# One embedding field fewer looked up on TensorE, and VectorE's operations cut in halves until the gate

### What does this kernel compute?

```python
xe = emb[x + OFFSETS[None, :]]                      # (512, 39, 16)
z = jnp.max(xe, axis=2)
a = relu(relu(z @ sen_w1.T + sen_b1) @ sen_w2.T + sen_b2)
x_sen = a[:, :, None] * xe
def bilinear_all(v, W):
    proj = jnp.einsum('bfe,de->bfd', v, W)
    return (proj[:, I_IDX] * v[:, J_IDX]).reshape(B, -1)   # 741 pairs x 16
h = jnp.concatenate([bilinear_all(xe, Wb1), bilinear_all(x_sen, Wb2)], axis=1)
for w, b, g, be in layers:                          # 23712 -> 400 -> 400 -> 400
    h = relu(bn(h @ w.T + b, g, be))
return h @ mw3.T + mb3
```

### What was edited?

17 fields are looked up instead of 18, so the ninth group has one field and field 17 (in block 2) is gathered: 88 indirect DMAs instead of 84, and 28 instead of 24 before block 2 is whole, 60 instead of 56 before block 3 is whole. For steps 4 to 16 of branch 0, each of VectorE's three operations of a step (feat, w_lo, feat_lo) is issued as two, of tiles 0 and 1 and of the rest; the semaphore is raised by the second.

```diff
-PICKED = 18
+PICKED = 17
...
-GROUPS = [(a, a + GROUP) for a in range(0, PICKED, GROUP)]
+GROUPS = [(a, min(a + GROUP, PICKED)) for a in range(0, PICKED, GROUP)]
...
-            def product(br, kind, J, s, T, R, from_chip):
+            def product(br, kind, J, s, T, R, from_chip, parts):
...
+                for a, b in parts:
+                    dst = feat[0:R, s, a:b, :]
...
+                        first = proj_t[:, br, a:b, :]
+                        second = emb_t[:, J % 2, :].unsqueeze(1) if from_chip else opB[:, s, 0:1, :]
+                        second = second.to_broadcast([P, b - a, BATCH])
+                    last = dve.tensor_tensor(dst, first, second, ALU.mult)
+                last.then_inc(feat_ready, 1)
...
+                parts = [(0, 2), (2, T)] if br == 0 and n0 <= GATE_AFTER else [(0, T)]
...
-                    product(br, kind, J, s, T, R, n0 == FROM_CHIP)
+                    product(br, kind, J, s, T, R, n0 == FROM_CHIP, parts)
                     dve.wait_ge(w_hi_ready, n0 + i + 1)
-                    dve.tensor_tensor(w_lo[0:R, s, 0:T, :], w_raw[0:R, s, 0:T, :],
-                                      w_hi[0:R, s, 0:T, :].bitcast(fp32), ALU.subtract).then_inc(w_lo_ready, 1)
+                    for a, b in parts:
+                        last = dve.tensor_tensor(w_lo[0:R, s, a:b, :], w_raw[0:R, s, a:b, :],
+                                                 w_hi[0:R, s, a:b, :].bitcast(fp32), ALU.subtract)
+                    last.then_inc(w_lo_ready, 1)
                     dve.wait_ge(feat_hi_ready, n0 + i + 1)
-                    dve.tensor_tensor(feat_lo[0:R, s, 0:T, :], feat[0:R, s, 0:T, :],
-                                      feat_hi[0:R, s, 0:T, :].bitcast(fp32), ALU.subtract).then_inc(feat_lo_ready, 1)
+                    for a, b in parts:
+                        last = dve.tensor_tensor(feat_lo[0:R, s, a:b, :], feat[0:R, s, a:b, :],
+                                                 feat_hi[0:R, s, a:b, :].bitcast(fp32), ALU.subtract)
+                    last.then_inc(feat_lo_ready, 1)
```

More of the change, by code:

```diff
@@ L828, in gate @@
                     dve.tensor_tensor(rows, rows, a, ALU.mult).then_inc(gated, 1)
-            def product(br, kind, J, s, T, R, from_chip):
[L832 to L846, removed]
+            def product(br, kind, J, s, T, R, from_chip, parts):
+                for a, b in parts:
+                    dst = feat[0:R, s, a:b, :]
+                    if kind == "diag":
+                        first, second = opA[0:R, a:b, :], opC[0:R, a:b, :]
+                    elif J == 1:
+                        first = proj_t[:, br, 0:1, :].to_broadcast([P, b - a, BATCH])
+                        second = opB[:, s, a:b, :]
+                    elif J == 2:
+                        r, rr = a // 2, b // 2
+                        dst = dst.rearrange("p (r i) b -> p r i b", i=2)
+                        first = proj_t[:, br, 0:2, :].unsqueeze(1).to_broadcast([P, rr - r, 2, BATCH])
+                        second = opB[:, s, r:rr, :].unsqueeze(2).to_broadcast([P, rr - r, 2, BATCH])
+                    else:
+                        first = proj_t[:, br, a:b, :]
[3 more added lines that the diff above has]
+                last.then_inc(feat_ready, 1)
             def weights_low(n):
```

### Where does the old version spend its time?

One profiled execution on the slowest core, in us unless ns is written; L12 is line 12 of the kernel. 1 busy time (PEld: TensorE's weight loads), 2 busy tenths in 40 slices (PEclk: granted clock), 3 DMA queues, 4 the chain that ended last, 5 costly groups with the idle time before them and its releaser, 6 DMA issues.

```text
span 490.4 us, 6584 instructions
## 1 busy us (share of the span) xinstructions
PE 479.7 (98%) x2612; PEld 453.9 (93%) x2612; DVE 349.8 (71%) x326; ACT 215.8 (44%) x206; POOL 125.1 (26%) x102
## 2 busy tenths in 40 slices
PE   8999999999998999999999999999999999999997
PEld 5999999989998989999899999999999999999762
DVE  6888878657768865964858867768778776671675
ACT  5874535234344434333534335254434424251564
POOL 6778888878860000000000000000000000000230
DMA  8367888445773571429789885433965542400000
GB/s 205 92 202 244 286 206 280 136 142 169 225 216 113 166 256 55 143 78 303 230 297 348 215 233 181 144 84 132 264 187 178 172 160 88 147 31 1 0 2 0
DMA packets 35690, 81.07 MB, mean 165 GB/s; under 512 B 6050, under 2 KB 9644, under 8 KB 35565
## 3 DMA queue, kind: packets, MB, share of 16 engines
q1 hardware_dynamic: 29361, 73.28, 47.6%
q10 hardware_dynamic: 3616, 6.75, 3.8%
q0 software_dynamic: 2688, 0.69, 1.3%
HBM read 70.41 MB, written 6.62 MB: 157 GB/s over the span
## 4 chain that ended last, share of the span: by engine, by line
PE 58%; POOL 23%; issue 6%; DVE 6%; DMA 3%; ACT 3%; ACTq 0%; SPq 0%; DVEq 0%
POOL rows_b L548 23%; PE looked L1110 9%; PE looked L1111 9%; PE looked L1112 9%; PE distance L1112 9%; PE distance L1110 9%; PE distance L1111 9%; DMA opB<-blocks 2%; DVE feat_lo L961 1%; PE looked L1198 1%; DVE stats L982 1%; DMA rows_b<-in_emb,table_row 1%; DVE feat L846 1%; DVE w_lo L958 1%; ACT feat_hi L701 1%
## 5 line engine op out<-in xcount | busy, mean ns | idle before, releaser
L699 ACT ACTIVATE w_hi<-w_raw 128x1600 fp32r<-128x1600 f32 (+2 forms) x48 | 67.0, 1395 | 162.0 <-PE distance L1112 148.8
L958 DVE TENSOR_TENSOR w_lo<-w_raw,w_hi 128x1600 fp32r<-128x1600 f32 (+2 forms) x48 | 78.8, 1642 | 78.5 <-ACT w_hi L699 78.5
L1110 PE MATMUL looked<-w_hi,feat_hi 128*128 128x400 f32 (+1 forms) x364 | 127.3, 350 | 3.4 <-DVE feat_lo L961 3.1
L1111 PE MATMUL looked<-w_lo,feat_hi 128*128 128x400 f32 (+1 forms) x364 | 125.5, 345 | 0.0
L1112 PE MATMUL looked<-w_hi,feat_lo 128*128 128x400 f32 (+1 forms) x364 | 125.3, 344 | 0.0
L1112 PE MATMUL distance<-w_hi,feat_lo 128*128 128x400 f32 (+1 forms) x364 | 125.1, 344 | 0.0
L1110 PE MATMUL distance<-w_hi,feat_hi 128*128 128x400 f32 (+1 forms) x364 | 125.0, 344 | 0.0
L1111 PE MATMUL distance<-w_lo,feat_hi 128*128 128x400 f32 (+1 forms) x364 | 124.5, 342 | 0.0
L548 POOL DMA_INDIRECT rows_b<-in_emb,table_row x84 | 115.4, 1373 | 25.6 <-issue 25.3
L961 DVE TENSOR_TENSOR feat_lo<-feat,feat_hi 128x2048 fp32r<-128x2048 f32 (+2 forms) x48 | 98.8, 2059 | 1.9 <-ACT feat_hi L701 1.9
L556 POOL TENSOR_TENSOR feat_lo<-feat,feat_hi 100x512 fp32r<-100x512 f32 x6 | 7.7, 1291 | 324.5 <-ACT feat L730 324.5
(11 more groups left out here) (149 smaller groups left out, 299.9 us busy)
## 6 DMA issues: line engine op xcount, KB each, us to landing
w_raw<-in_w SPq DMA_DIRECT2D x30, 800.0 KB, 4.6
w_raw<-in_w SPq DMA_DIRECT2D x20, 600.0 KB, 3.8
opB<-blocks SPq DMA_DIRECT2D x29, 256.0 KB, 4.6
opC<-blocks SPq DMA_DIRECT2D x7, 768.0 KB, 6.0
opB<-blocks SPq DMA_DIRECT2D x7, 512.0 KB, 6.1
blocks<-emb_t ACTq DMA_DIRECT2D x6, 512.0 KB, 3.4
opB<-blocks SPq DMA_DIRECT2D x2, 1024.0 KB, 9.1
blocks<-proj_t ACTq DMA_DIRECT2D x7, 256.0 KB, 3.8
```

What stands on the lines that cost most here:

```text
L699: act.activation(w_hi[0:R, s, 0:T, :], w_raw[0:R, s, 0:T, :], ACT.Copy).then_inc(w_hi_ready, 1)
L958: dve.tensor_tensor(w_lo[0:R, s, 0:T, :], w_raw[0:R, s, 0:T, :], w_hi[0:R, s, 0:T, :].bitcast(fp32), ALU.subtract).then_inc(w_lo_ready, 1)
L1110: pe.matmul(out, hi, w_hi[0:R, s, q, :], start=start, stop=False)
L1111: pe.matmul(out, hi, w_lo[0:R, s, q, :], start=False, stop=False)
```

### How fast was the old version?

| | before |
|---|---|
| median of 3 executions | 491.99 us (489.84 to 492.61) |
| the profiled execution | 492.27 us, span 490.4 us |
| TensorE matmul busy | 479.7 us (98%) |
| VectorE busy | 349.8 us (71%) |
| ScalarE busy | 215.8 us (44%) |
| GpSimd busy | 125.1 us (26%) |
| indirect DMAs of GpSimd | 84, 115.4 us busy, 1373 ns mean, from 4.3 to 145.0 us |
| GpSimd's share of the chain that ended last | 23% |
| granted TensorE clock | 1.00 |

### What did the forecast say?

TensorE was taken to bound the kernel almost everywhere, except where it needs gathered rows. At block 3, four more gathers (5.0 us) less 1.5 us from halves gave 3.5 us more: 495.5 us, between 490.3 and 499.0.

### Faster or slower?

The edit hardly moved the run time (+0.49%).

The kernel with the change takes 493.7 us (median of 20 executions, 490.07 to 495.82), the kernel before 491.25 us (20 executions): a ratio of 1.0049, 95% interval 1.0034 to 1.0065, so 2.4 us slower. Against the kernel before on another occasion it measured 1.0043 (1.0020 to 1.0065).

What follows compares the result with a forecast made beforehand.

Steps and rivals of the forecast that it cites:

- direction: Whole kernel: the change makes it slower; slower by over 0.5% was given 0.60, faster by over 0.5% 0.13.
- size: Whole kernel: 495.5 us forecast, from TensorE waiting 3.5 us longer at block 3.
- place: Transposes of block 3: they wait 0.6 us for rows_b before, would need the 60th gather, and wait 3.5 us longer.
- the halves: VectorE's split operations, steps 4 to 8: most gathers catch every second half and gain 1 to 2 us; 1.5 us counted.
- the range: Whole kernel: the time was to lie between 490.3 and 499.0 us.
- gathered rows on TensorE's path: TensorE bounds the kernel almost everywhere, except where its own order needs gathered rows, directly once: 0.6 us at block 3.
- the sum: Block 3: four more gathers cost 5.0 us, less 1.5 us from halves, so TensorE waits 3.5 us longer; look-up 0.
- within 0.5%: Whole kernel: outcome with the time within 0.5% of before, given 0.27.
- four gathers more at 1.25 us each: GpSimd before block 3: 8 gathers in 10 us while VectorE stands, so four more cost 5.0 us.
- the wait at the gate moves along: Gate of branch 0: the 1.8 us wait behind the last gather shifts with the rest.
- the look-up saves nothing: Opening: one field less saves TensorE about 1.1 us, but the first product can't start before feat_lo at 28.87 us; counted 0.

### Why the forecast's direction and size held, and its place did not

**The main cause, in one statement.** With 17 fields looked up, block 2 needs 28 gathers instead of 24, and the 28th meets the 800 KB load of step 3's weights in the DMA engines. In two profiled executions TensorE stood 1.4 and 2.7 us for it at the transposes of block 2; behind the longer stall it worked some 3 us at half clock, and the mean granted clock was below 0.999 in 15 of the 20 executions of the change. With that load held back until the gathers have landed, and nothing else altered, the changed kernel took 490.82 us, against 493.26 us for the change beside it (ratios to before 0.9993 and 1.0043): the collision accounts for the loss of 2.4 us, as closely as the intervals tell. Whether a smaller cost of the field is left beside the gain of the halves (0.9974 alone) the intervals don't tell.

**Right: the direction, the range and that gathered rows on TensorE's path set the loss.** 495.5 us was forecast (3.5 slower), 493.7 measured (2.4 slower). That the size came so near is in good part luck: the 3.5 us were worked out for block 3, where nothing was lost, and of the three things that made the loss, the slack of block 2, the load and the slow clock, none was in the sum. The ratio of 1.0049 also lies on the border between the two likeliest outcomes of the forecast, slower by over 0.5% (0.60) and within 0.5% (0.27).

**Wrong: the place.** The forecast took the one wait for rows that the trace shows, 0.6 us at the transposes of block 3, and let the four gathers lengthen it by 3.5 us. That wait vanished: the 60th gather, the last of block 3, started at 98.07 us, no later than the 56th had before (98.33), while TensorE came 4.0 us later. The new wait came one block earlier, at block 2. Block 2 had no wait before and so was passed over, but its slack could be read there. The 24th and the 28th gather and TensorE's transposes in the trace of before:

```profile
37.94 0.94 POOL L548 DMA_INDIRECT rows_b<-in_emb,table_row  x1 [0.30 <-issue]
...
43.61 2.03 POOL L548 DMA_INDIRECT rows_b<-in_emb,table_row  x1 [0.30 <-issue]
...
43.77 0.60 PE L1030 MATMUL tail<-ident,rows_b 128*128 128x128 f32 x4
```

and the gathers' queue counted to 40 and to 41 us, with what the gathers from 44.6 to 46 us took from issue to landing, all in the trace of before:

```profile
q0 software_dynamic: 751, 0.19, 4.3%
...
q0 software_dynamic: 768, 0.20, 4.2%
...
DMA to landing us min/median/max: 3.9/4.5/5.1
```

23 gathers are 736 packets and 24 are 768, so those of the 24th were half through at 40 us and all through by 41 (counted finer, by 40.25): block 2 had some 3 us of slack. The 28th of the same trace starts 5.7 us later and, the one of 5.1 us in the last line, lands near 48.7: 4.9 us too late for transposes at 43.77. With 17 fields and no halves the stall was 4.7 us in the profiled execution.

**Left out: the landing.** The sum priced four gathers more at 1.25 us each. That price was GpSimd's, taken from 90 to 100 us, and it holds at block 2 too (38.53, 39.78, 41.03, 42.29 after). But the landing isn't paid in GpSimd's time: the last one waited for the 800 KB load, 47.62 - 42.29 = 5.3 us from its start to the transposes. With the load held back it was 45.86 - 43.18 = 2.7 us.

**Half right: the halves.** The forecast read that a gather ends 0.82 us after the operation it meets, that halves of 2048 elements end 1.13 us apart, and that a gather just misses every second one, and gave them 1.5 us. The relation is there, but beside it stands a second one that the forecast hadn't: with the halves about as many of the longer gathers end 0.2 to 0.35 us after a tensor_tensor as end 0.82 us after one (23 and 19, against 7 and 41 in the kernel before). So the size was too small: from the 36th to the 56th gather, the stretch up to block 3 for which 1.5 us were forecast, the kernel before takes 39.90 us (58.43 to 98.33) and with the halves alone 36.17 us (56.17 to 92.34), 3.7 us less; with 17 fields it is 1.7 us less (38.21 without halves, 36.56 with them; one profiled execution each). Up to the 84th, with 18 fields, it is 84.98 against 79.66 us, 5.3 us less. The halves alone are worth 1.4 us of time (489.89 against 491.27 us, ratio 0.9974). Beside 17 fields it is worth next to nothing: 1.0053 without the halves, 1.0049 and 1.0043 with them, intervals that overlap. The reason is in the traces: TensorE, late from block 2, no longer waits at block 3 or at the gate whether or not the gathers come sooner. The stall and the halves pay for the same waits.

**Wrong: the wait at the gate moves along.** The forecast let the wait of 1.8 us behind the last gather move along with the rest. It went. TensorE started the transposes of block 2 3.85 us later than before (43.77, 47.62), those of block 3 4.0 us later (100.78, 104.78), those of block 4 3.9 us (154.38, 158.31), while the last gather started earlier (143.41, 142.28). The projection of block 4 is only 1.9 us late (163.34, 165.27). Of the last 1.1 us that this execution makes good, most is a wait of 0.95 us in branch 1, at 240.7 us of before, that is missing after; with the halves alone, where TensorE isn't late, it is there (1.08 us). What removed it wasn't tried.

**Right: the look-up saves nothing.** One field less to look up was counted as no gain. The first product waited 1.45 us for VectorE's feat_lo instead of coming earlier (29.63 us, against 29.01 before).

**The clock.** It wasn't in the sum. In the 20 executions of the change the time goes with the granted clock: median 491.3 us at 0.999 or more (5), 493.7 at 0.996 or 0.997 (10), 495.0 at 0.993 (5). With matmuls of no use in place of the stall the clock stayed at 1.000 in all 12 executions, and the time was 492.92 us, 0.3 to 0.8 us under the change (493.26 and 493.7) although these matmuls take 2.75 us (in the profiled execution). So, by the medians, the clock has at least that share. An estimate for the profiled execution (492.99 us): some 2.8 us of work at half clock, from 47.6 to 50.4 us, would take 1.4 us at full clock, so 1.4 us went there beside the 2.7 us of the stall, and part of both came back where later waits vanished. The executions of 495.0 us lie some 2 us above the run with useless matmuls, but how long they stood isn't on record; the clock's exact share stays open. In the profiled executions stalls of 2.4 us or more at block 2 were paid twice, by the wait and by slow work behind it, and those of 1.3 and 1.4 us once.

### What carries over to other kernels?

When work is moved onto a queue that serves several consumers in order, look at every consumer, and above all at those that wait for nothing: their slack is the landing of their last transfer against their own start, and the moved work is first paid where that is smallest. Then ask what else is in the DMA engines when the last transfer comes: a small gather that everything waits for should be through before a big load that nobody needs yet is issued. When one change makes an engine late and another shortens waits further on, their prices don't add up (here 0.9974 for the halves alone, next to nothing beside the field); try each alone.

### What did the runs show of the hardware?

- A gather of 32 packets (128 rows of 64 bytes) whose instruction had ended at 43.23 us moved one packet up to 46.0 us while a load of 800 KB went through at up to 378 GB/s; with the load held back all 32 went within 0.5 us (45.0 to 45.5). The Trainium skill, DMA: Bandwidth & Descriptors, section Queues, rings and completion order, says that each DMA engine takes turns between the queue rows for which it has work, a packet at a time, where a packet is typically some 9 to 17 descriptors; by that a gather that stood in the queue would have come through in between. In this execution it did not, and whether its descriptors stood in the queue before 46.0 us the trace doesn't show; in another execution of the same kernel the queue moved 13 of that gather's packets by 45.0 and 30 by 46.0 us.
- GpSimd's gather instruction takes 0.94 us at the least. Stretched ones, up to 3.03 us, mostly end 0.82 us after the end of a tensor_tensor of VectorE (41 of 51 in the kernel before) or 0.2 to 0.35 us after one (7 of 51; with the halves alone 23 of 46). The Trainium skill, GPSIMD Engine Reference, section 1. Specifications, says that GpSimd's interfaces to SBUF are shared with VectorE, with contention for VectorE's instructions with two SBUF inputs, among others; the traces agree, and the times above are the price.
- TensorE's clock went to 0.50 (1.2 GHz) in or just behind stalls of 2.4, 2.7 and 4.7 us in three profiled executions. It stayed at 1.00 through stalls of 1.3 and 1.4 us at the same place in two, and through one of 1.8 us at the gate of the kernel before.
